# Order of the last output projection and the first feed-forward layer on TensorE

**Profiler page.** One profiled execution on the slowest core, in us unless ns is written; L12 is line 12 of the kernel. 1 busy time (PEld: TensorE's weight loads), 2 busy tenths in 40 slices (PEclk: granted clock), 3 DMA queues, 4 the chain that ended last, 5 costly groups with the idle time before them and its releaser, 6 DMA issues. The chain is left out here.

```text
span 528.4 us, 14189 instructions
## 1 busy us (share of the span) xinstructions
PE 475.4 (90%) x4662; PEld 439.3 (83%) x4662; DVE 394.4 (75%) x1882; ACT 368.0 (70%) x1394; POOL 261.4 (49%) x349
## 2 busy tenths in 40 slices
PE   3766889999998989999999999999999998989572
PEld 2756788999998989999999999999999977879361
DVE  3765678888888888777778778877777776368874
ACT  2534886868687878888878777888878767534545
POOL 0434445656565755455544545445554455233561
PEclk9889999999999999999999999999999999998767
DMA  7730000000000004000000000000000000040003
GB/s 236 246 150 1 1 2 2 2 2 2 1 2 1 2 2 118 3 2 1 2 1 2 1 3 2 2 1 3 1 2 2 2 2 2 0 165 2 2 13 87
DMA packets 15864, 14.25 MB, mean 27 GB/s; under 512 B 2864, under 2 KB 13488, under 8 KB 15664
## 3 DMA queue, kind: packets, MB, share of 16 engines
q1 hardware_dynamic: 14384, 12.94, 7.9%
q10 hardware_dynamic: 1408, 0.40, 0.4%
HBM read 12.16 MB, written 1.18 MB: 25 GB/s over the span
## 5 line engine op out<-in xcount | busy, mean ns | idle before, releaser
L609 ACT ACTIVATE P<-P,at_negmax 128x128 f32<-128x128 f32 x512 | 198.9, 396 | 79.5 <-DVE at_negmax L783 79.5
L1022 POOL TENSOR_TENSOR P<-P,at_inv 128x512 f32<-128x512 f32 x128 | 136.6, 1078 | 132.3 <-DVE at_inv L793 132.3
L809 DVE COPY at_PT<-late_bank 128x512 f32<-128x512 f32 x128 | 87.7, 688 | 35.4 <-PE late_bank L444 35.0
L783 DVE CUSTOM_DVE_ANT_0 P<-late_bank,maskb 128x128 f32<-128x128 f32 x512 | 111.2, 286 | 1.5 <-PE late_bank L461 1.5
L609 ACT ACTIVATION_READ_ACCUMULATOR P<-P,at_negmax 128x1 f32 x512 | 100.2, 196 | 0.0
L444 PE MATMUL late_bank<-ident,P 128*128 128x128 f32 x512 | 76.6, 273 | 4.1 <-DVE at_negmax L783 2.3
L444 PEld LDWEIGHTS late_bank<-ident,P 128*128 128x128 f32 x512 | 59.6, 140 | 10.7 <-issue 6.1
L461 PE MATMUL late_bank<-at_k,at_q 64*128 64x128 f32 x1024 | 65.8, 278 | 1.9 <-DVE at_k L801 1.9
L461 PEld LDWEIGHTS late_bank<-at_k,at_q 64*128 64x128 f32 x1024 | 59.7, 188 | 5.9 <-issue 2.3
L476 PE MATMUL late_bank<-at_PT,V 128*64 128x128 f32 x1024 | 63.0, 276 | 0.0
L476 PEld LDWEIGHTS late_bank<-at_PT,V 128*64 128x64 f32 x1024 | 55.2, 137 | 3.9
(11 more groups left out here) (182 smaller groups left out, 1084.2 us busy)
## 6 DMA issues: line engine op xcount, KB each, us to landing
ctxT_raw<-in_ctxT SPq DMA_DIRECT2D x1, 1024.0 KB, 8.9
out<-xres SPq DMA_DIRECT2D x4, 224.0 KB, 2.5
x<-in_xT SPq DMA_DIRECT2D x1, 768.0 KB, 9.2
xres<-in_x SPq DMA_DIRECT2D x1, 768.0 KB, 12.5
tap_rows<-in_short_wT SPq DMA_DIRECT2D x3, 192.0 KB, 6.7
sa_wq_raw<-in_sa_wq SPq DMA_DIRECT2D x1, 512.0 KB, 8.5
sa_wk_raw<-in_sa_wk SPq DMA_DIRECT2D x1, 512.0 KB, 9.0
sa_wv_raw<-in_sa_wv SPq DMA_DIRECT2D x1, 512.0 KB, 9.8
```

The lines of the kernel that those rows point to most:

```text
L609: last = nc.scalar.activation(P[:, n % 2, h, :], P[:, n % 2, h, :], ACT.Exp, scale=-1.0, bias=negmax[:, n % 2, h:h + 1], accum_out=total[: ...
L783: last = nc.vector.tensor_tensor_reduce(P[:, n % 2, h, :], score_bank(h), k.maskb[:, cols(n)], scale=1.0, scalar=3.0e38, op0=ALU.add, op1= ...
L809: nc.vector.tensor_copy(PT[:, HQ * g:HQ * g + HQ, :], banks[T_BANK[g % 2]][:].rearrange("p (h l) -> p h l", h=HQ)).then_inc(pt_ok, 1)
L1022: nc.gpsimd.tensor_tensor(tile, tile, inv[:, n % 2, HQ * g:HQ * g + HQ].unsqueeze(2).to_broadcast([128, HQ, 128]), ALU.mult).then_inc(norm ...
```

**Starting point.**

- median of 3 runs: 533.53 us (531.28 to 536.49)
- profiled execution, its own time: 530.23 us
- its span in the profile: 528.4 us
- TensorE matmul busy: 475.4 us (90%)
- VectorE busy: 394.4 us (75%)
- ScalarE busy: 368.0 us (70%)
- GpSimd busy: 261.4 us (49%)
- mean granted TensorE clock: 0.968 of full speed

**Computes.**

```python
x = layernorm(x + mixer(x))                  # gated causal convolutions
# self attention and cross attention, 16 heads of 64
a = attention(x, x, mask, sa_wq, sa_wk, sa_wv, sa_wo, sa_bo)
x = layernorm(x + a, ln1_g, ln1_b)
a = attention(x, ctx, mask, ca_wq, ca_wk, ca_wv, ca_wo, ca_bo)   # ends in: out @ wo + bo
x = layernorm(x + a, ln2_g, ln2_b)
h = gelu(x @ fc1_w + fc1_b)                  # first feed-forward layer, 128 -> 512
x = layernorm(x + h @ fc2_w + fc2_b, ln3_g, ln3_b)   # second layer, 512 -> 128
x = layernorm(x)
x = layernorm(x + experts(x))                # 16 per-position experts, one shared
```

**Change tried.** On TensorE the output projection of the last item (31) is put ahead of the first layer of group 0. The other engines' programs and all waits are the same.

```diff
             x_transpose(ITEMS - 3)
             pe.wait_ge(k.ff_lo, 2)
             pe.wait_ge(pt_ok, 4 * ITEMS)
+            out_proj(ITEMS - 1)
             hidden(k, pe, 0)
-            out_proj(ITEMS - 1)
             x_transpose(ITEMS - 2)
             hidden(k, pe, 1)
             x_transpose(ITEMS - 1)
             pe.wait_ge(ot_ok, 2 * ITEMS)
             fc2_sum(k, pe, 0)
```

**Effect.** Change in run time: +0.57%.

The changed kernel took 536.26 us (median of 22 executions, 534.47 to 540.09), the kernel before 533.89 us (22, 530.1 to 537.53). The ratio is 1.0057, 95% interval 1.0035 to 1.008: slower by about 3.0 us (1.9 to 4.3) by the ratio; the two medians differ by 2.4 us.

What follows compares the result with a forecast made beforehand. The prediction took TensorE to set the pace, group 0's second feed-forward layer ending the first block. A new 1.53 us wait less a lost 0.48 us gave 1.05 us, added to 533.53 for 534.5 us, range 531.5 to 537.5 us.

Steps and rivals of the forecast that it cites:

- What bounds the kernel there: End of the first block: TensorE comes last with group 0's second feed-forward layer, VectorE idle 2.79 us for it.
- The new wait of 1.53 us and the lost one of 0.48 us: TensorE idles 1.53 us before the last projection, for `at_OT`; the later transpose no longer waits 0.48 us for the residual.
- Their sum, 1.05 us: Group 0's second layer on TensorE starts 1.05 us later (1.53 - 0.48), and everything behind it moves as much.
- the clock's: Later groups: the later start may shift TensorE's slow stretch off the chain, 1.3 us back on two or three, about 531.5 us.
- The normalisation of the last sequence: Last sequence's layer normalisation comes some 1.3 us earlier, but a later group needs it first, so it buys nothing.
- GELU of group 0: Activation after group 0's first layer comes later but ends near 460.5, ahead of the second layer's start at 462.72.
- The range and the class: Whole kernel: 531.5 to 537.5 us; chances 0.02 faster by over 1%, 0.94 within 1%, 0.04 slower by over 1%.

**Why the prediction was right in the place and short in the size.**

**The measured cause.** The change makes the second feed-forward layer of group 0 start 1.09 us later: 9.41 instead of 8.32 us behind the transpose of item 29, TensorE's last instruction ahead of the change and the mark for what follows, in both traces of the changed kernel. Everything behind that layer, the meeting of the engines included, starts later by as much. The measured 3.0 us (1.9 to 4.3) are more than that; some 2 us (0.8 to 3.2) come on top, in stretches whose instructions are the same. That a late start brings a cost of this size without the idle time or the new order was measured: with the idle time filled by products nobody reads (start 0.98 us later than before) the kernel still took 1.0054 times the time of before, and with the old order and a forced wait (1.70 us later) 1.0059. With the projection in the middle of the first layer, so that the start came 0.37 us earlier than before, it took 1.0011 times that time, not told from 1. That the extra 2 us are made by TensorE's clock fits the traces but is in part argued, as said below.

**What bounds the kernel there: right.** TensorE's second layer of group 0 ends the block, and VectorE opened the next one after the same 2.79 us of idle time in the traces before and after.

**The new wait of 1.53 us and the lost one of 0.48 us: right.** The projection waited 1.50 us, and the transpose behind the first layer had no wait left. With the projection between the second and third block of the first layer both waits were gone and the start came 0.37 us earlier than before, where the sum of rows had said 0.4.

**Their sum, 1.05 us: right for the local part (1.09), too small for the kernel.** The term that failed is the clock's, which the prediction set at zero in the likeliest case and named only as a way to a faster kernel, by 1.3 us on two or three groups. Its rows show only one such slow group, and in the profiled execution it went the other way: the second layer of group 3 took 6.33 us instead of 5.12, and the stretch from the second layer of group 0 to the end ("the tail") 69.97 instead of 66.73 us. But a second execution of the changed kernel had a tail of 66.75 us, so the long one does not belong to the code. In all eight traces of this and the test kernels the tail's length goes with the place of the clock's first fall in it: 69.9 to 70.0 us where it falls 20.8 to 21.8 us behind the start of that layer, 66.7 at 22.1 to 22.15, 68.5 to 68.7 at 22.45 to 23.6.

In 29 executions of the changed kernel none had a mean granted clock of 0.966 or more; of the kernel before 10 of 29 had, with spans of 528.2 to 530.3 us, while the changed kernel never got below 532.6. A delay of 3.40 us, made by products nobody reads in front of the first layer, brought such executions back (7 of 12) and took 535.44 us, no more than the changed kernel's 536.26 as far as the intervals tell (1.0013 to 1.0084 and 1.0035 to 1.008). So the cost beyond the delay did not grow with its length. That it depends on where the delay puts the later work against the clock's falls fits this, but the trace of that kernel had a tail of 68.65 us where 66.7 was expected.

**The normalisation of the last sequence: wrong, without harm.** It was said to come 1.3 us earlier and to buy nothing, as a later group needs it first. But TensorE's own order has its transpose ahead of group 0's second layer, so that layer does wait for it. Its residual came 1.00 us earlier (3.89 instead of 4.89 us behind the transpose of item 29), but the normalising instruction came later: it started 7.73 us behind the mark, the transpose of item 29 (466.45 - 458.72), and before 6.58 us (459.93 - 453.35). In VectorE's program it stands behind the low half of the transposed item before (466.25), and TensorE makes that transpose only after the first layer of group 0. GpSimd delivered the rows at 467.87, and TensorE's weight load, idle 0.17 us for them, began 0.06 us later. It cost nothing: in the kernel before, the same load also began 0.06 us behind its rows (461.41 against 461.35), and from the transpose of item 30 to the second layer of group 0 it is 2.97 us now and 2.99 us before.

**GELU of group 0: right.** It was said to come later and still to end ahead of the layer that reads it; it ended at 466.05, 2.08 us ahead of it.

**The range and the class: right.** The medians of 536.26 and 537.84 us lie within 531.5 to 537.5 and just above it; the first is that of 22 executions, and the change stayed within 1%. The range is wide because the kernel before varies by that much; that the times fall in it says little of the mechanism, and the 1.05 us of the sum lie below the measured 1.9 to 4.3 us.

**What stays open.** Where the extra 2 us lie in executions without a trace is not known. Over 29 executions each, the mean granted clock was 0.961 for the changed kernel and 0.962 for the one before, a difference that by itself does not give 2 us; it would have to be the place of the low stretches and not their sum. The traces show that the place makes the tail longer or shorter, not how often each length comes, nor how a delay changes that, as the place differs between executions of one kernel. That the change makes long executions more frequent rests on the counts and the ratios. Also, the stretch from the start to the transpose of item 29 varied by more than 5 us between traces (453.23 to 458.72 us for the same instructions), the difference arising in the first 71 us. Both traces of the changed kernel have the longest (457.04 and 458.72; the six others 453.23 to 455.60), and nothing shows whether that is chance. The kernel before against a second copy of itself gave 1.002 (0.9985 to 1.0056), so a difference between copies is not excluded as a part of the excess.

**What to carry to other kernels.**

Before a product that waits is put ahead of one that doesn't, read when its operand is ready: here the old order hid a 1.53 us wait behind 2.82 us of free work, and half of that work would have been enough to hide it and to remove the second wait too. When following a moved wait, go through every engine's program order, not only through the data: a result that is ready earlier may be used later. Where the end of a kernel has stretches at either level of TensorE's clock, a delay of 1 us can go with a cost of 3, and a single trace of each kernel does not tell why; compare many executions, and traces of the same code first.

**What the runs showed of the hardware.**

- With the same code the tail (from the second layer of group 0 to the end) took 69.97 us in one execution and 66.75 us in another. The clock fell 21.77 us behind the same instruction in the first and 22.15 us in the second, and stayed at 1.2 GHz for 6.80 and 3.40 us. The Trainium skill, "TensorE: Matmul & The Clock Gate", section "Part 1: The HAM clock gate", says that the gate's watching runs free and does not begin anew with a kernel, so the moment of a change differs from run to run. The two traces of one kernel agree.
- The clock fell while TensorE was busy without a gap (3.40 of 3.40 us before, 6.80 of 6.80 us in the changed kernel). What went before were the 34 products of one column each (L1249), which started 3.1 us ahead of the fall in the changed kernel (486.80) and 3.5 us ahead of it in the kernel before (480.30). The long low stretch then covers the whole second layer of group 3 but its end.
- In the changed kernel an idle time of TensorE of 1.50 us in front of the projection left the granted clock at 1.00 for the next 21.77 us of the tail and all that lies between.
